# Attention stage: rounded score products and their maxima taken bank by bank, output projection written to the projections' bank behind the transposes

### What is the reference?

```python
lqs = x @ proj_local;  gqs = x @ proj_global          # two branches
# each branch, windows of 128 tokens, 16 heads of width 8:
scores = einsum('bhqd,bhkd->bhqk', q, k) * scale + mask   # mask adds 1 above the diagonal
a = softmax(scores);  o = einsum('bhqk,bhkd->bhqd', a, v);  branch = o @ W_out.T + b_out
fused = w[0] * local_out + w[1] * global_out
x = layernorm(x + (layernorm(fused) * ln_gamma + ln_beta))
```

### Which lines change?

The rounded products of the four head groups go one bank at a time: groups 0 and 1 at the start of a unit, group 2 between the exact scores and the values' product, group 3 behind the values' product. Each has its own reduction of one bank, and group 2 may start only when the reduction of group 0 is done (group 3: of group 1). The output projection moves from bank 4 to free columns of bank 6 (where q, k, v are projected), from the first to the second unit of a window, one step after its inputs were copied (four buffers of `onT`, not two); the rounded products no longer wait for its reading, but ScalarE's reading of q, k, v does. The maxima are transposed and copied ahead of the outputs; the statistics and GpSimd's inner normalisation of a window move by one unit.

```diff
-        TR, Y, TO = psum[4][:, 0:P], psum[4][:, P:2 * P], psum[5][:, 0:P]
+        TR, TO, Y = psum[4][:, 0:P], psum[5][:, 0:P], psum[6][:, 3 * P:4 * P]
...
-            def max_scores(u, r, half, w=0):
-
-                if half == 0:
+            def max_scores(u, r, g):
+
+                if g == 0:
                     pe.wait_ge(q_ready, u + 1)
                     pe.wait_ge(kx_ready, u + 1)
                     wait(pe, mxT_ready, u)
-                    wait(pe, y_read, w)
+                elif g == 1:
                     wait(pe, onT_ready, u - 4)
                 else:
-                    pe.wait_ge(m_read, 2 * u + 1)
-                for n in range(2):
-                    rows = slice((2 * half + n) * QUAD, (2 * half + n + 1) * QUAD)
-                    mm = pe.matmul(M[:, n * 512:(n + 1) * 512], qr[r][rows, :],
-                                   kx[r][rows].rearrange("p j k -> p (j k)"), start=True, stop=True)
-                mm.then_inc(m_done, 1)
+                    pe.wait_ge(m_read, G * u + g - 1)
+                rows = slice(g * QUAD, (g + 1) * QUAD)
+                pe.matmul(M[:, g % 2 * 512:(g % 2 + 1) * 512], qr[r][rows, :],
+                          kx[r][rows].rearrange("p j k -> p (j k)"), start=True, stop=True).then_inc(m_done, 1)
...
-            def out_project(w, maxima):
+            def out_project(w, i):
                 pe.wait_ge(onT_ready, 2 * w + 2)
                 wait(pe, y_read, w)
-                pe.wait_ge(mxT_ready, maxima)
-                pe.matmul(Y, onT[0][:], wos[0][:], start=True, stop=False)
-                pe.matmul(Y, onT[1][:], wos[1][:], start=False, stop=True).then_inc(y_done, 1)
+                pe.matmul(Y, onT[2 * i][:], wos[0][:], start=True, stop=False)
+                pe.matmul(Y, onT[2 * i + 1][:], wos[1][:], start=False, stop=True).then_inc(y_done, 1)
...
-                    if next_one:
-                        max_scores(u + 1, (r + 1) % RING, 0, w - 2 + b)
+                    maximum(0)
+                    maximum(1)
                     if here:
                         scores(u, r)
+                    maximum(2)
                     if there(u - 2, UNITS):
                         values(u - 2, b, (r - 2) % RING)
-                    if next_one:
-                        max_scores(u + 1, (r + 1) % RING, 1)
+                    maximum(3)
                     if here:
                         shift(u, b)
                         mask()
                     if there(u + 3, UNITS):
                         project(u + 3, 1 - b)
-                    maxima = u + 2 if next_one else UNITS
-                    if there(u - 3, UNITS):
-                        turn_back(u - 3, maxima)
                     if next_one:
                         turn_max(u + 1, 1 - b)
+                    if there(u - 3, UNITS):
+                        turn_back(u - 3, u + 2 if next_one else UNITS)
                     if there(u - 2, UNITS):
                         turn_sums(u - 2)
-                    if b == 0 and there(w - 2):
-                        out_project(w - 2, maxima)
+                    if b == 1 and there(w - 2):
+                        out_project(w - 2, i)
...
-            def read_qkv(u, b, r):
+            def read_qkv(u, b, r, w):
 
                 act.wait_ge(qkv_done, u + 1)
                 wait(act, s_done, G * (u - 3))
+                wait(act, y_read, w)
...
-            def reduce_max(u, b, half):
-                dve.wait_ge(m_done, 2 * u + half + 1)
-                dve.tensor_reduce(m32[b][:, 2 * half:2 * half + 2, 0:J],
-                                  M.rearrange("p (g j k) -> p g j k", j=J, k=P),
+            def reduce_max(u, b, g):
+                dve.wait_ge(m_done, G * u + g + 1)
+                dve.tensor_reduce(m32[b][:, g, 0:J], M[:, g % 2 * 512:(g % 2 + 1) * 512].rearrange("p (j k) -> p j k", k=P),
                                   AX.X, ALU.max, negate=True).then_inc(m_read, 1)
...
                     if next_one:
-                        reduce_max(u + 1, 1 - b, 0)
-                    if b == 1 and there(w - 2):
-                        fused_stats(w - 2)
+                        for g in range(G - 1):
+                            reduce_max(u + 1, 1 - b, g)
+                    if b == 0 and there(w - 3):
+                        fused_stats(w - 3)
+                    if b == 1 and there(w - 3):
+                        residual_stats(w - 3)
                     if next_one:
-                        reduce_max(u + 1, 1 - b, 1)
-                    if b == 0 and there(w - 3):
-                        residual_stats(w - 3)
+                        reduce_max(u + 1, 1 - b, G - 1)
                     if b == 1 and c is not None:
                         low_w4(c)
-                    if there(u - 3, UNITS):
-                        copy_back(u - 3, 1 - b, w - 2 + b)
                     if next_one:
                         read_max(u + 1, 1 - b)
-                    if b == 0 and there(w - 2):
-                        fuse(w - 2)
+                    if there(u - 3, UNITS):
+                        copy_back(u - 3, (r - 3) % RING, w - 3 + b)
                     if there(u - 2, UNITS):
                         normalise(u - 2)
+                    if b == 1 and there(w - 2):
+                        fuse(w - 2)
```

More of the change, by code:

```diff
@@ L276, in build @@
         on = st("on", [P, G, 2, 2, HD])
-        onT = [st(f"onT{i}", [P, P]) for i in range(2)]
+        onT = [st(f"onT{i}", [P, P]) for i in range(RING)]
         fused = st("fused", [P, P])
@@ L398, in max_scores @@
                     wait(pe, mxT_ready, u)
-                    wait(pe, y_read, w)
+                elif g == 1:
                     wait(pe, onT_ready, u - 4)
                 else:
-                    pe.wait_ge(m_read, 2 * u + 1)
-                for n in range(2):
-                    rows = slice((2 * half + n) * QUAD, (2 * half + n + 1) * QUAD)
-                    mm = pe.matmul(M[:, n * 512:(n + 1) * 512], qr[r][rows, :],
-                                   kx[r][rows].rearrange("p j k -> p (j k)"), start=True, stop=True)
-                mm.then_inc(m_done, 1)
+                    pe.wait_ge(m_read, G * u + g - 1)
+                rows = slice(g * QUAD, (g + 1) * QUAD)
+                pe.matmul(M[:, g % 2 * 512:(g % 2 + 1) * 512], qr[r][rows, :],
+                          kx[r][rows].rearrange("p j k -> p (j k)"), start=True, stop=True).then_inc(m_done, 1)
             def turn_max(u, b):
-                pe.wait_ge(m_read, 2 * u + 2)
+                pe.wait_ge(m_read, G * u + G)
                 pe.transpose(TR, m32[b][:].rearrange("p g r -> p (g r)"), ident).then_inc(mT_done, 1)
@@ L460, in turn_back @@
                 wait(pe, onT_ready, u)
-                pe.wait_ge(m_read, 2 * maxima)
+                pe.wait_ge(m_read, G * maxima)
                 pe.transpose(TO, on[:].rearrange("p g a e d -> p (g a e d)"), ident).then_inc(oT_done, 1)
-            def out_project(w, maxima):
+            def out_project(w, i):
                 pe.wait_ge(onT_ready, 2 * w + 2)
                 wait(pe, y_read, w)
-                pe.wait_ge(mxT_ready, maxima)
-                pe.matmul(Y, onT[0][:], wos[0][:], start=True, stop=False)
-                pe.matmul(Y, onT[1][:], wos[1][:], start=False, stop=True).then_inc(y_done, 1)
+                pe.matmul(Y, onT[2 * i][:], wos[0][:], start=True, stop=False)
+                pe.matmul(Y, onT[2 * i + 1][:], wos[1][:], start=False, stop=True).then_inc(y_done, 1)
             def steps(w, i, c):
@@ L477, in steps, with maximum @@
                     here, next_one = there(u, UNITS), there(u + 1, UNITS)
-                    if next_one:
-                        max_scores(u + 1, (r + 1) % RING, 0, w - 2 + b)
+                    def maximum(g):
+                        if next_one:
+                            max_scores(u + 1, (r + 1) % RING, g)
+                    maximum(0)
+                    maximum(1)
                     if here:
                         scores(u, r)
+                    maximum(2)
                     if there(u - 2, UNITS):
                         values(u - 2, b, (r - 2) % RING)
-                    if next_one:
-                        max_scores(u + 1, (r + 1) % RING, 1)
+                    maximum(3)
                     if here:
@@ L774, in steps @@
                     if there(u + 3, UNITS):
-                        read_qkv(u + 3, 1 - b, (r + 3) % RING)
+                        read_qkv(u + 3, 1 - b, (r + 3) % RING, w - 2 + b)
                         read_values(u + 3, (r + 3) % RING)
@@ L1056, in normalise, with copy_back @@
                 last.then_inc(on_ready, 1)
-            def copy_back(u, b, w):
+            def copy_back(u, r, w):
                 dve.wait_ge(oT_done, u + 1)
                 wait(dve, y_done, w)
-                dve.tensor_copy(onT[b][:], TO).then_inc(onT_ready, 1)
+                dve.tensor_copy(onT[r][:], TO).then_inc(onT_ready, 1)
```

(23 more changed lines are left out.)

### Where does the old version spend its time?

The page is one execution under the profiler, slowest core; times in us unless marked ns, Lnnn a source line. Parts: engine busy times, 40 slices in busy tenths (PEclk is TensorE's granted clock), DMA queues, the critical chain, the costliest instruction groups (busy, mean ns, idle before and its releaser), DMA issues.

```text
span 1617.5 us, 44378 instructions
## 1 busy us (share of the span) xinstructions
PE 1392.2 (86%) x14426; PEld 997.2 (62%) x14426; DVE 1174.4 (73%) x2741; ACT 1045.9 (65%) x2347; POOL 910.6 (56%) x1421
## 2 busy tenths in 40 slices
PE   2888888888888888888878688888887899999997
PEld 1666666666666666666546355555554688888885
DVE  2677776777777777777669599999999566666664
ACT  1877777777777777777546344444443777777774
POOL 0255554555555545555578688888887244444443
PEclk9999999999999999999979799999999899999999
DMA  8000000000000000000000000000000000000000
GB/s 229 9 7 5 6 5 6 5 5 6 5 5 6 5 5 6 5 6 5 3 1 0 1 1 1 0 0 0 0 0 2 1 7 13 13 13 13 13 13 20
DMA packets 31928, 18.03 MB, mean 11 GB/s; under 512 B 2704, under 2 KB 30480, under 8 KB 31888
## 3 DMA queue, kind: packets, MB, share of 16 engines
q1 hardware_dynamic: 29008, 14.18, 3.2%
q10 hardware_dynamic: 2880, 3.35, 0.6%
HBM read 13.33 MB, written 4.19 MB: 11 GB/s over the span
## 4 chain that ended last, share of the span: by engine, by line
PE 58%; DVE 20%; issue 10%; POOL 5%; SPq 2%; POOLq 2%; DVEq 2%; ACT 1%; DMA 0%; ACTq 0%
PE bank L635 20%; PE bank L447 8%; PE bank L418 7%; PE bank L405 6%; DVE bank L1205 4%; DVE prod L1196 4%; PE bank L427 3%; PE bank L389 3%; DVE mxT L1046 2%; PE bank L436 2%; PE bank L468 2%; DVE kvl L1186 2%; POOL rs L1320 1%; POOLq L1369 1%; PE bank L391 1%
## 5 line engine op out<-in xcount | busy, mean ns | idle before, releaser
L1039 DVE TENSOR_REDUCE m<-bank 128x8 f32<-128x1024 f32 x256 | 313.5, 1225 | 136.0 <-PE bank L405 127.4
L1349 POOL TENSOR_TENSOR kx<-kT,cst 128x512 fp32r<-128x512 f32 x128 | 133.1, 1040 | 334.3 <-ACT kT L739 332.3
L760 ACT ACTIVATE probs<-bank 128x1024 f32<-128x1024 f32 x256 | 248.1, 1021 | 61.2 <-PE bank L436 61.2
L405 PE MATMUL bank<-kx,qr 32*128 32x512 f32 x512 | 128.9, 497 | 81.2 <-DVE mxT L1046 47.6
L742 ACT ACTIVATE qx<-bank,bqs,cst 128x128 f32<-128x128 f32 x512 | 195.0, 487 | 0.0
L1450 POOL TENSOR_TENSOR hal<-gated,hah 128x512 fp32r<-128x512 f32 x64 | 82.1, 1294 | 172.7 <-ACT hah L925 172.4
L1414 POOL TENSOR_TENSOR kv<-va,phi 128x1152 f32<-128x1152 f32 x64 | 149.0, 2329 | 35.0 <-DVE phi L1180 35.0
L447 PEld LDWEIGHTS bank<-probs,vz 128*32 128x32 f32 x4096 | 104.6, 110 | 98.7 <-issue 72.1
L863 ACT ACTIVATE kvh<-kv 128x720 fp32r<-128x720 f32 x64 | 51.4, 803 | 171.4 <-POOL kv L1414 171.4
L418 PE MATMUL bank<-qx,kT 32*128 32x512 f32 x1024 | 148.0, 616 | 0.0
L934 ACT ACTIVATE hid<-bank,scol 128x512 f32<-128x512 f32 x128 | 88.3, 690 | 86.4 <-PE bank L635 86.2
(11 more groups left out here) (196 smaller groups left out, 3895.9 us busy)
## 6 DMA issues: line engine op xcount, KB each, us to landing
xTw<-in_xT SPq DMA_DIRECT2D x64, 64.0 KB, 1.8
X<-in_x SPq DMA_DIRECT2D x8, 512.0 KB, 10.7
out_y<-X SPq DMA_DIRECT2D x16, 256.0 KB, 2.3
w<-in_h1T ACTq DMA_DIRECT2D x1, 1024.0 KB, 10.5
w<-in_h2T ACTq DMA_DIRECT2D x1, 1024.0 KB, 13.6
cst<-in_cst SPq DMA_DIRECT2D x1, 392.0 KB, 3.6
w<-in_w3T ACTq DMA_DIRECT2D x1, 256.0 KB, 5.9
w<-in_w1T ACTq DMA_DIRECT2D x1, 256.0 KB, 6.2
```

The lines of the kernel that those rows point to most:

```text
L405: mm = pe.matmul(M[:, n * 512:(n + 1) * 512], qr[r][rows, :], kx[r][rows].rearrange("p j k -> p (j k)"), start=True, stop=True)
L760: act.activation(probs[b][:, 2 * half:2 * half + 2].rearrange("p g j q -> p (g j q)"), S[:, half * 1024:(half + 1) * 1024], ACT.Exp).then_ ...
L1039: dve.tensor_reduce(m32[b][:, 2 * half:2 * half + 2, 0:J], M.rearrange("p (g j k) -> p g j k", j=J, k=P), AX.X, ALU.max, negate=True).then ...
L1349: pool.tensor_tensor(kx[r][:], kT[r][:].unsqueeze(1).to_broadcast([P, J, P]), cst[:, C_MK:C_MK + J].unsqueeze(2).to_broadcast([P, J, P]), ...
```

### What were the times without the change?

| | before |
|---|---|
| time, median of 3 runs | 1618.96 us (1617.19 to 1620.75) |
| profiled execution: time / span | 1619.25 / 1617.5 us |
| TensorE matmul busy, whole span | 1392.2 us (86%) |
| VectorE, ScalarE, GpSimd busy | 1174.4, 1045.9, 910.6 us |
| from 50 to 750 us (700 us in the attention stage): TensorE, VectorE, ScalarE, GpSimd busy | 606.03, 499.13, 533.03, 368.00 us |
| granted clock in that stretch | 1.00 |

### What did the forecast say?

TensorE's in-order list was taken to bound the attention stage: 24.0 - 1.8 + 0.9 = 23.1 us per four units, 32 times, saving 29 us. Forecast 1590 us, between 1552 and 1618.

### What happened to the run time?

Run time went down by 2.7%.

| | before | after |
|---|---|---|
| time, median | 1619.86 us (4 runs) | 1576.26 us (4 runs, 1572.63 to 1578.10) |
| profiled span | 1617.5 us | 1576.2 us |
| TensorE matmul busy, share of the span | 86% | 91% |
| four units of the attention stage | 23.97 us | 22.42 us |

The ratio of the times is 0.9731, with a 95% interval from 0.9705 to 0.9758: the change makes the kernel 2.7% faster, by 43.6 us. The last write of the stage's result begins at 819.7 us before and at 778.2 us after, 41.5 us earlier, and the spans differ by 41.3 us; the later stages are as long as before (798 us).

The account below looks back on a forecast made before the run.

Parts of the forecast that it names:

- TensorE's in-order list: Attention stage: TensorE's instruction order sets the end, with one VectorE detour at each unit's end; 24.0 us per four units.
- the sign of both parts: Attention stage, per four units: moved projection and earlier maxima copy gain 1.8 us; single banks cost 0.8 plus 0.1 us.
- the gain of the moved projection: Unit end: projection behind the transposes covers TensorE's idleness; with earlier maxima copy 0.9 us per window, 1.8 per four units.
- the net cost of the single banks: Values' product starts later, part comes back: 0.2 us net per unit, 0.8 per four, plus 0.1 for VectorE's tail.
- the order of the copies: Unit end: transposing and copying the maxima ahead of the outputs brings 0.1 us in each unit.
- the values' product to be held up: Within a unit: group 2's product stands ahead and waits for group 0's reduction; values start 0.2 to 0.5 us later.
- the tail behind the split: VectorE finishes later behind the weight split: 0.1 us added per four units.
- before the shifts: Within a unit: one product less stands ahead of the shifts, so part of the values' delay comes back; 0.2 us net.
- The price of the reduction: VectorE's reduction of 512 columns: estimated 0.69 us, between 1.22 us for 1024 columns and 0.29 us for a 128-column copy.
- The rival: Values held up 0.5 us per unit, nothing back, ScalarE's wait 0.3 us per window: 1645 us; chance of slower 0.13.
- ScalarE's new wait for the projection's reading: ScalarE's reading of q, k, v waits for the projection's reading; expected to follow, 0.3 us per window in the slower case.

### Why was the prediction right, and where its terms were not?

The forecast was faster by 29 us, 1590 us with a range of 1552 to 1618 us; measured were 1576.3 us, faster by 43.6 us. That TensorE's in-order list bounds the stage, the sign of both parts and the range held. One term of the sum, the gain of the moved projection, was too small; another, the net cost of the single banks, came out in size but not in the way that I gave.

**The main cause.** The kernel is faster because the next unit no longer waits for the output projection's fresh inputs and for its reading, and most of the projection's own time is covered by a wait that exists anyway. With the moved projection and the changed order of transposes and copies, but with rounded products and maxima in pairs as before, the kernel took 1548.6 us, 70 us less than before; with nothing but the single banks on the kernel before it took 1638.3 us, 19 us more. The single banks are a loss in both settings: 19 us on the kernel before, 28 us beside the moved projection. The change as made is the sum of a large gain and this loss. The move of the statistics and of GpSimd's inner normalisation by one unit belongs to the moved projection and was not tried without it.

**How the gain is made up.** Before, a window's projection waited for two copies of its own unit, ran, was read by VectorE (0.30 us), and only then could the next rounded products enter its bank: in the window shown 1.2 us from the end of the maxima's copy to the next start, where a unit without projection needs 0.2 us. With the projection in bank 6 but still behind the copies of its own unit the changed kernel took 1605.6 us: the wait for the reading was gone, and TensorE still idled ahead of the projection. In the place that the change gives it, the inputs have lain copied for a unit, and the projection's 0.44 us run in large part in the time in which the next unit would wait for the copy of the maxima: a unit with it takes 2.09 us from mask to the next start, one without it 1.95 us, so 0.14 us of it still show. This place brings 29 us more. The Trainium skill's page "PSUM — Partial Sum Buffer", section "PSUM bank collisions raise a hardware error", says that TensorE's write and another engine's access to one bank must not coincide; by that rule the wait for the reading goes with the shared bank and can't simply be dropped. No run here tried it without the wait.

**The term that was mis-sized.** I took 0.9 us of gain per window, 1.8 us per four units, for the moved projection and the earlier copy of the maxima, with 0.3 us of the projection left standing. Without the single banks four units shortened from 23.97 to 21.55 us, by 2.4 us. The two kinds of window show where the 0.6 us come from. In a window without the weight split the two stretches from mask to the next start sum to 5.36 us before (3.22 + 2.14) and 4.41 us with the maxima in pairs (2.26 + 2.15): 0.95 us, near what I took. In a window with the split they sum to 6.07 us (3.22 + 2.85) and 4.56 us (2.41 + 2.15): 1.51 us. So the term that I left out is the weight split, which VectorE does in every second window ahead of the maxima's copy. Before, it held up one unit and the projection the other; now both fall into one unit, and the projection hides behind the split. Of the 0.56 us, 0.37 us are the split itself, whose first two operations take 0.58 us and not 0.95 us in that kernel: this part is not the projection's. What I took for the order of the copies, 0.1 us per unit or 0.4 us per four, was too large: with the outputs ahead of the maxima again the changed kernel took 22.58 us per four units and not 22.42 us, 0.16 us.

**The cost of the single banks.** I expected the values' product to be held up by 0.2 to 0.5 us, since group 2's rounded product stands ahead of it and waits for a reduction. It started 1.29 us after the unit's start before (404.48 - 403.19) and starts 1.82 us after it now (403.78 - 401.96), in other units 1.70 to 1.75 us: the upper end. My net cost, 0.9 us per four units with the tail behind the split, agrees with the runs: 22.42 us with single banks and 21.55 us with pairs. That is in part luck, as it is made of 1.8 us lost and 0.9 us given back, and the second comes back elsewhere than I said. I expected it before the shifts, as one product less stands there; from values to mask both kernels take 1.84 us. It comes back at the end of the unit. The last reduction covers one bank and ends 0.40 us after the first mask product, not 0.95 us (410.85 + 0.69 - 411.14, and 406.04 + 1.23 - 406.32), so the split and the copy behind it start sooner, where I had put down 0.1 us for a later tail (the unit with the split needs 2.09 us behind its mask, with pairs 2.41 us); and the next unit's first product needs only bank 4 free, so it waits for one copy and not for two. On the kernel before, the same edit costs 0.56 us per four units. Single reductions with group 2's product behind the values' product were not tried, so it is argued from the trace, and not shown by a run, that this product's place makes the loss.

**The price of the reduction was right.** I put a reduction of 512 columns at 0.69 us from 1.22 us for 1024 columns and 0.29 us for a copy of 128; the profile after has 688 ns. The Trainium skill, "VectorE: DVE Perf Modes", section "The TRN2 errata — SBUF-src ops pay a fixed extra latency per instruction", lists VectorE's operations from PSUM to SBUF at 120 cycles plus one per element (without a perf mode) at 0.96 GHz; an estimate by it is 658 ns. The measured means give nearly the same slope, (1225 - 688)/512 = 1.05 ns per column, and a fixed part of about 150 ns, which is more than the 125 ns of the page; the measurement decides. Four such instructions for two add about 0.3 us of instruction time per unit, 0.2 us of busy VectorE, as they overlap a little ((340.6 - 313.5)/128). The first of them is on the path, between group 0's product and group 2's.

**The rival.** The way to slower that I gave, values held up 0.5 us per unit and nothing given back, was half true: the stretch from start to mask did grow by 1.8 us per four units. It did not decide, as 3.4 us were saved between mask and next start. ScalarE's new wait for the projection's reading (0.40 and 0.49 us in two windows) held up nobody that the trace shows: its exponentials still waited for the mask afterwards.

**What the sum left out.** 1.55 us per four units, 32 times, is 50 us, and the stage ended 41.5 us earlier. In the profiled executions the first units took 4.6 us longer: the fourth unit to start after 40 us did so at 55.79 us before and at 60.35 us after. TensorE's products took their longer duration for longer there (see the last section); with the projection back in the first unit, where they were short from 46.37 us on, three units took 15.7 us from 41.66 us, as against 19.7 us after and 15.2 us before. The remaining 3.5 us were not taken apart. Without these 8 us, which I had not looked for, the time would have been further from my number.

### What carries over to other kernels?

A product that is needed late should be placed where its inputs have long been ready and where the engine would wait anyway, in a bank that nothing urgent needs: then it costs little (0.14 of its 0.44 us here), while behind fresh copies it costs its own time, theirs and that of its reading. Splitting a produce-and-reduce pair into finer steps pays at the end of the loop body, where it lets the next step start sooner, and costs where a fine step is put ahead of other work and waits for its partner; price both before doing it, and time the parts of a combined change by themselves. Cut the loop body at a fixed instruction and compare both pieces: a small net difference can hide two large ones. Do this for each kind of body, as what stands in every second one can hold the part that the sum left out.

### What did the runs show of the hardware beyond that?

TensorE's start at low clock lasted differently long. The last of the three projections of a unit took 0.64 us at 39.29 us in the kernel before and 0.39 us from 45.09 us on. After the change, and also with single banks alone, with pairs and with the other order, the same product still took 0.63 or 0.64 us at 52 us; with single banks alone it still took 0.63 us at 60.90 us. With the projection in the first unit it was 0.39 us from 46.37 us on. Timeline after:

```profile
45.80 0.64 PE L391 MATMUL bank<-wcT,xTw 128*128 128x128 f32 x2
...
52.30 0.64 PE L391 MATMUL bank<-wcT,xTw 128*128 128x128 f32 x2
...
59.38 0.39 PE L391 MATMUL bank<-wcT,xTw 128*128 128x128 f32 x2
```

The granted clock follows this in the changed kernel (0.50 from 40 to 50 us, which is 1.2 GHz, 0.63 in the next 10 us and 1.00, 2.4 GHz, behind them). It does not with the single banks alone, where it reads 1.00 from 30 to 70 us although the products took 0.63 us, nor in the kernel before, where it reads 1.00 at the product of 0.64 us: here the durations are the better witness. The Trainium skill, "TensorE: Matmul & The Clock Gate", section "What's actually happening", says that the moment at which the full clock comes varies from run to run. The traces show it at different times in different kernels; one profile of each doesn't tell chance from the order of the work, and this stays open. Seven executions of the kernel before had mean granted clocks from 0.965 to 0.983 and took 1616.75 to 1625.50 us.

The weight split's first two operations took different times with the same work. In the kernel before they took 0.54 and 0.41 us, with operations of GpSimd's inner normalisation beside both. In the changed kernel they took 0.33 and 0.33 us, beside one operation of GpSimd (`z<-z,mv`), which itself took 0.51 us and not 0.40 us. With the maxima in pairs they took 0.33 and 0.25 us, the second with nothing on GpSimd beside it. So the time goes with what GpSimd does at that moment, and a move of the normalisation by one unit changes it; no run moved the normalisation alone.
